# One-core graph network: ScalarE fetches 17 instead of 8 tiles of layer 4, in two bursts of row loads per group

### What is the reference?

```python
h = jnp.maximum(_layernorm(x, axis=-1), 0.0)
all_h = jnp.einsum('ni,rio->rno', h, weight)            # 8 relations
msg = all_h[etypes, src] * norm                         # one row of 128 floats per edge
out = jax.ops.segment_sum(msg, dst, num_segments=6250)
x = x + out + h @ loop_weight
```

### What does the change do?

An entry of `SINGLES` names the engine, the first single's group, the distance in groups between singles, how many rows one burst loads, how many turns ahead of its group the copy is placed, and, new, the number of bursts per turn. For ScalarE in layer 4 the first single is group 90 + 23 instead of 90 + 42, the distance 16 instead of 33 groups, and there are two bursts of four rows per turn instead of one. That makes 17 single tiles for 8, so 1160 tiles are left to GpSimd's gathers in this stage for 1169. The first burst stands at the start of the turn as before, the second one between the steps of the dense tiles, when half of the turn's budget is used up (or at the end of the turn, where no steps are left). All other entries keep one burst.

```diff
-SINGLES = {1: (("sp", 14, 13, 12, 0), ("act", 39, 33, 4, 2)), 3: (("sp", 14, 11, 12, 0), ("act", 42, 33, 4, 4))}
+SINGLES = {1: (("sp", 14, 13, 12, 0, 1), ("act", 39, 33, 4, 2, 1)), 3: (("sp", 14, 11, 12, 0, 1), ("act", 23, 16, 4, 4, 2))}
...
-            for who, first, step, load, lead in SINGLES.get(layer, ()):
+            for who, first, step, load, lead, bursts in SINGLES.get(layer, ()):
                 singles[who] = list(range(g0 + first, ng - 8, step))
-                pace[who] = load, lead
+                pace[who] = load, lead, bursts
...
-            def single_rows(g):
+            def single_rows(g, burst=0):
                 for who in singles:
-                    load, lead = pace[who]
+                    load, lead, bursts = pace[who]
+                    if burst >= bursts:
+                        continue
                     for j, at in enumerate(singles[who]):
-                        r0 = (g - (at - lead + (-P // load) - 1)) * load
+                        r0 = ((g - (at - lead + (-P // (load * bursts)) - 1)) * bursts + burst) * load
...
-                        if lead and g == at - lead:
+                        if lead and g == at - lead and burst == 0:
                             single_copy(at)
...
                 credit += per_turn
+                second = layer in SINGLES
                 while credit > 0:
                     cost = next(pack_steps, None)
                     if cost is None:
                         dense3_left = False
                         break
                     credit -= cost
+                    if second and credit < per_turn / 2:
+                        single_rows(g0 + turn, 1)
+                        second = False
+                if second:
+                    single_rows(g0 + turn, 1)
```

### What does the profiler show before the change?

How to read it: one execution, slowest core, us unless ns; L and a number is a source line. 1 busy time by engine, 2 the same in 40 slices (tenths; PEclk the granted TensorE clock), 3 DMA queues, 4 the chain that set the end, 5 groups by cost and what they waited for, 6 DMA issues and landing times.

```text
span 5167.5 us, 95601 instructions
## 1 busy us (share of the span) xinstructions
PE 3805.2 (74%) x22393; PEld 2928.7 (57%) x22393; DVE 2950.5 (57%) x9884; ACT 1575.0 (30%) x5791; POOL 3593.4 (70%) x3826
## 2 busy tenths in 40 slices
PE   3889999665566656665666588868899999999553
PEld 2345555565555555555555455545677777777443
DVE  7998876476556566666666744444544444333332
ACT  5555444333333333333333401132112222221000
POOL 5355554577777777777777477757777777777776
PEclk7799999788778788778877799989999999998655
DMA  4234444555555555555555565557222222222222
GB/s 125 72 124 131 145 147 138 145 164 167 167 170 165 163 166 167 165 166 165 166 165 164 162 203 193 199 159 250 71 55 54 55 53 55 54 53 56 56 76 55
DMA packets 334896, 672.76 MB, mean 130 GB/s; under 512 B 85000, under 2 KB 186188, under 8 KB 324860
## 3 DMA queue, kind: packets, MB, share of 16 engines
q0 software_dynamic: 152192, 362.26, 25.8%
q1 hardware_dynamic: 172524, 299.49, 17.6%
q10 hardware_dynamic: 9616, 4.86, 0.4%
HBM read 545.57 MB, written 113.38 MB: 128 GB/s over the span
## 4 chain that ended last, share of the span: by engine, by line
POOL 34%; PE 28%; issue 14%; DVE 11%; SPq 7%; DMA 3%; ACT 2%; DVEq 1%; ACTq 0%; POOLq 0%
POOL rows L1627 29%; PE ps L2853 5%; POOL third L1627 5%; PE ps L2748 5%; PE ps L2760 5%; SPq L1548 4%; PE ps L2811 3%; PE ps L2838 3%; DVE tmp L2147 2%; DVE oneh L2056 1%; SPq L1544 1%; PE ps L2697 1%; PE ps L2818 1%; DVE turned_words L2148 1%; DVE rows L2148 1%
## 5 line engine op out<-in xcount | busy, mean ns | idle before, releaser
L1627 POOL DMA_INDIRECT rows<-tab_rel,third x1169 | 1158.9, 991 | 356.6 <-issue 349.6
L1627 POOL DMA_INDIRECT rows<-tab_hp,idx_src x1092 | 1051.4, 963 | 340.1 <-issue 326.9
L1627 POOL DMA_INDIRECT rows<-tab_h,idx_src x790 | 772.6, 978 | 538.8 <-PE ps L2818 273.8
L2876 PE MATMUL ps<-third 128*128 128x128 f32 x3126 | 589.4, 347 | 703.8 <-DVE third L2177 703.4
L2876 PEld LDWEIGHTS ps<-third 128*128 128x128 f32 x3126 | 506.6, 246 | 773.7 <-DVE third L2177 773.5
L1878 ACT ACTIVATE turned_words<-turned_words 128x128 f32<-128x128 f32 x1563 | 463.2, 297 | 1196.3 <-DVE turned_words L2192 1170.7
L2853 PE MATMUL ps<-third,h 128*128 128x385 bf16 (+1 forms) x3626 | 743.9, 336 | 44.4 <-DMA h<-cnt_d 24.4
L2811 PE MATMUL ps<-oneh,rows 128*128 128x128 f32 x2406 | 394.4, 316 | 235.6 <-DMA rows<-tab_rel,third 108.4
L2853 PEld LDWEIGHTS ps<-third,h 128*128 128x128 bf16 x3626 | 352.0, 100 | 294.7 <-issue 30.8
L2811 PEld LDWEIGHTS ps<-oneh,rows 128*128 128x128 f32 x2406 | 348.9, 223 | 293.9 <-issue 159.7
L1627 POOL DMA_INDIRECT third<-tab_hp,idx_src x432 | 415.0, 961 | 132.0 <-issue 128.4
(11 more groups left out here) (306 smaller groups left out, 5699.4 us busy)
## 6 DMA issues: line engine op xcount, KB each, us to landing
third<-dst_flat SPq DMA_DIRECT2D x390, 256.0 KB
third<-tab_hp SPq DMA_DIRECT2D x3712, 1.0 KB
cnt_d<-h SPq DMA_DIRECT2D x37, 1568.0 KB, 5.9
h<-cnt_d SPq DMA_DIRECT2D x37, 1568.0 KB
key<-tab_rel SPq DMA_DIRECT2D x3328, 0.5 KB
tab_rel<-third SPq DMA_DIRECT2D x49, 512.0 KB, 3.3
third<-tab_hp ACTq DMA_DIRECT2D x1408, 1.0 KB
rows<-tab_rel,third POOLq DMA_INDIRECT x1169
```

The source lines that it names most:

```text
L1627: pool.indirect_dma_start(out=to[:, t, 0:n], out_offset=None, in_=table[:, :], in_offset=bass.IndirectOffsetOnAxis(ap=idx[:, col:col + 1], ...
L2876: last = pe.matmul(ps_t[sl][:, t * P:(t + 1) * P], onehT[:, sl, t * P:(t + 1) * P], pwin[:, st["v"] % 2, :], start=True, stop=True)
```

### What were the times without the change?

| | before |
|---|---|
| median of 3 runs | 5177.33 us (5177.29 to 5177.38) |
| profiled execution, its own time | 5169.47 us |
| profiled execution, span | 5167.5 us |
| PE busy | 3805.2 us (74%) |
| POOL busy | 3593.4 us (70%) |
| DVE busy | 2950.5 us (57%) |
| ACT busy | 1575.0 us (30%) |
| gathers of layer 4 (`rows<-tab_rel,third`) | 1169, from 3641.4 to 5155.7 us |

### What was predicted before the run?

The prediction took GpSimd's gathers to bound the stage. It counted a gain of 11.2 to 11.7 us for nine gathers, took off 0 to 1 us for short slot waits, and forecast 5166 us, with a range of 5163 to 5175 us.

### Faster or slower?

New time over old: 0.9986, so close to no change.

Over 40 runs of each kernel the median fell from 5174.93 us to 5167.61 us, by 7.3 us. The ratio is 0.9986 with a 95% interval of 0.9982 to 0.9991, which is 4.7 to 9.3 us. The profiled execution of the changed kernel took 5164.85 us, with a span of 5163.1 us (before: 5167.5 us).

What follows compares the result with a forecast made beforehand.

Steps and rivals of the forecast that it cites:

- GpSimd bounds the stage, and a gather is worth 1.24 to 1.295 us: Layer 4's gathers, 3641.4 to 5155.7 us: GpSimd sets the pace, each of its 1169 gathers costing 1.24 to 1.295 us.
- Nine gathers fewer: GpSimd's path in layer 4: the change takes nine gathers off it, a gain of 11.2 to 11.7 us.
- The term of 11.2 to 11.7 us: The gain on GpSimd's path in layer 4: nine gathers at 1.24 to 1.295 us each.
- It adds nine times 128 row loads and nine copies on ScalarE's queue: ScalarE's queue in layer 4: the added work, each burst of four loads taking at least 0.9 us of a 5 us turn.
- ScalarE's additional row loads make TensorE wait 10 to 30 us more: Dense part of layer 4: some evictions of counts come later, so TensorE waits 10 to 30 us more for them.
- These waits need not reach the end, as the ring of slots takes up TensorE's lag: Layer 4: TensorE lags five groups in a ring of ten; about 20 us more lag fits before a gather waits.
- The feared way to a slower kernel: Dense turns, some 200: second bursts delay evictions, 60 us of lag fill the ring, ending near 5205 us; slower had chance 0.11.

### Why was the prediction right in its way and range, and wrong in its sum?

The kernel took 5167.61 us and was 7.3 us faster (4.7 to 9.3). The forecast was a gain of 11 us and a time of 5166 us, in a range of 5163 to 5175. The gain is 0.14%: the outcome that had been held most likely (0.55), a gain of over 0.2%, did not come, and the one with a chance of 0.34, a time within 0.2%, did. The main cause of the outcome is this: GpSimd's gathers bound the last stage, and the change takes eight of them away, which is worth about 8 x 1.295 = 10.4 us; it gives back 5.6 us ahead of that stage, where SyncE now loads nine more rows of indices, one for each added tile, in front of stores that GpSimd waits for. In the two profiles GpSimd's wait there rose from 40.55 to 46.14 us. The sum of 4.8 us lies at the lower end of the measured interval; the other 2.5 us are within the uncertainty of the measurement and are left unexplained. That the forecast of 5166 us came within 2 us of the measured time is partly luck: the gain was put 4 us too high, but from a starting time of 5177.33 us (3 runs), where 40 runs of the same kernel gave 5174.93. And the room that the range had on the slow side was meant for another cost, late evictions inside the stage, and not for the 5.6 us that were missed.

- **GpSimd bounds the stage, and a gather is worth 1.24 to 1.295 us: right.** With 15 gathers left out and nothing in their place the kernel was 20 us faster (12 to 28), 1.3 us each. The time alone leaves 0.8 to 1.9 us for a gather; the stage of the kernel with eight gathers fewer and the added index loads out of the way was 11.3 us shorter, where 8 x 1.295 is 10.4.
- **Nine gathers fewer: wrong, it is eight.** The profile counts 1161 after 1169, and the copies from SyncE's spare buffers fell from 26 to 25. The two engines' lists of groups, in steps of 11 and 16, meet at group 225, and both engines fetch that tile. The term of 11.2 to 11.7 us shrinks to 9.9 to 10.4 us. Writing out the two lists from the diff would have shown it.
- **"It adds nine times 128 row loads and nine copies on ScalarE's queue": incomplete, and this is the step that cost most.** Each single also needs an index load on SyncE, in a loop over the same list outside the diff. 43 loads took 28.77 us and 34 took 22.79 us. With 36 more of them alone, in 23.02 us, the kernel took 24 us longer (17 to 32) and GpSimd's wait was 22.95 us longer. With the change's nine moved to where SyncE is idle, the wait was back at 40.77 us and the kernel 12 us faster than before (8 to 17).
- **ScalarE's additional row loads make TensorE wait 10 to 30 us more: too high.** Over the dense part its waits for evictions of counts rose from 22.4 to 29.0 us, by 6.6 us (from 3900 to 4700 us: from 19.1 to 25.4). Behind the dense part, where the prediction had TensorE catch up, it waited 78.7 us for other evictions of ScalarE, for 0.6 us before; this was not foreseen, and did not reach GpSimd either.
- **These waits need not reach the end, as the ring of slots takes up TensorE's lag: right.** TensorE lagged 6.7 groups at 4200 us in a ring of ten, for about 5 before. With all of the added loads but the 1169 gathers of before, the stage took 1511.5 us for 1514.3. GpSimd's gaps put down to TensorE came to 8.5 us for 7.0, none longer than 0.3 us. The feared way to a slower kernel, in which late evictions fill the ring, did not come about.

One sentence of the Trainium skill bears on the missed term: "DMA: Bandwidth & Descriptors", section "Issuing engines are not separate DMA queues", says that starting DMAs from several engines only saves the sequencer's time to initiate them, "which is usually small relative to the DMA itself". The rows here show a case where that time is the cost: 43 loads of 512 bytes hold SyncE's queue for 28.77 us. The same page, section "Rules for kernel authors", advises to coalesce many small transfers into one large one; no run here did that with the index loads.

### What carries over to other kernels?

A constant that sets how often something is done also drives loops outside the diff: look for every place that walks over the same list, and price its work in the stretch where it stands, not in the stage that the change is about. Waits further down the same queue are not to be counted as slack before a run has shown it: SyncE had waited 2.7 us for the data of its stores, and still nearly all of what the nine loads added, 5.6 of 5.98 us, reached GpSimd. And where two lists are spread over the same items with different steps, count the union and not the sum, and compare it with the count in the profile.

### What did the runs show of the hardware that was not expected?

One index load, 128 words at a stride from memory into one row, takes 0.64 to 0.67 us of SyncE's queue where many follow each other (22.79 us for 34, 23.02 us for 36, 28.77 us for 43). The median duration of one is 0.597 us, while a load of one whole row of 512 bytes at an address in a register has 0.225 us: the same bytes, 2.7 times the time. In the profile after the change:

```profile
L1489 SPq DMA_DIRECT2D key<-parked_rel x43: 501/597/1695, 3458.9 to 3487.1; - x43
L1556 SPq DMA_DIRECT2D key<-tab_rel x3328: 224/225/418, 3670.9 to 5106.0; - x196
```

The nine index loads that were moved behind the stores of the relation table, one after each, took 0.491 to 0.492 us each. Why they are shorter there was not followed up.

Behind the dense part a new wait appeared, in the view of the waits after the change (waiter, whom it waited for, us, times, longest):

```profile
PE ps L2695 <- ACT turned_words L1733: 78.7, 12, 7.9
```

Before, the corresponding wait was 0.6 us. TensorE waits there for evictions of ScalarE between 4792.7 and 4952.1 us, twelve of them of 128 x 512 elements, with a median of 0.586 us. The wait goes with the added row loads on ScalarE: it was 75.8 us with the change and its nine index loads moved, 38.8 us with the change's row loads but all gathers of before and only 8 of the 17 tiles copied, 0.6 us where only 15 gathers were left out, and none where only 36 index loads were added. Why the second is half of the first was not followed up. It cost nothing that the end shows: GpSimd's gathers ran on at their pace.
